# The delta scan without matmuls on constants between TensorE's real ones

## What was changed

The fill matmuls of the scan, their operand `busy`, its memset on VectorE and the PSUM bank `pW` are gone. With the memset, one of the eight signals that the engines wait for at the start of the scan is gone too. The fills of the output stage, a function of the same name there, stay.

```diff
         ones = s_.sb("ones", [P, P])
-        busy = s_.sb("busy", [P, 512], BF16)
...
-        pW = s_.ps("pW")
...
-        CONSTS, CLEARED = 9, 8
+        CONSTS, CLEARED = 9, 7
...
-        FILL_START, FILL_CROSS = 8, 3
-        FILLS, FILLQ = (4, 4, 4, 4, 4, 4, 8, 12), (2, 1, 0, 0, 0, 0, 4, 7)
...
-            def stay_busy(n):
-
-                for _ in range(n):
-                    pe.matmul(pW[:, :], busy[:, 0:P], busy[:, :], start=True, stop=True)
-
             pe.wait_ge(consts, CONSTS)
             pe.wait_ge(cleared, CLEARED)
-            stay_busy(FILL_START)
...
             for p in range(XS):
                 cross(0, p // GR, p % GR)
-                stay_busy(FILL_CROSS)
...
                     if more and p in (1, 3):
                         cross_super(c, p // 2)
-                    stay_busy((FILLQ if is_q(c) else FILLS)[p])
...
-            dve.memset(busy[:, :], 1.0).then_inc(cleared, 1)
             dve.memset(z0[:, :, :], 0.0).then_inc(cleared, 1)
```

## The program it belongs to

```python
def _delta_scan(q, k, v, a, beta):
    def step(S, inp):
        q_t, k_t, v_t, a_t, b_t = inp
        sk = jnp.einsum('ndq,nq->nd', S, k_t)
        err = sk - v_t
        S = S * a_t[:, :, None] - (b_t[:, None] * err)[:, :, None] * k_t[:, None, :]
        o_t = jnp.einsum('ndq,nq->nd', S, q_t)
        return (S, o_t)
    ...
    _, o = lax.scan(step, S0, xs)
```

## Baseline

| | |
|---|---|
| time, median of 3 executions | 1453.28 us (1441.68 to 1492.1) |
| profiled execution, its own time | 1451.32 us |
| its span on the slowest core (core 4) | 1449.4 us |
| spans of the eight cores | 1393.8 to 1449.4 us |
| mean granted TensorE clock, core 4 / core 1 (the shortest span) | 0.841 / 0.891 |
| TensorE busy | 1174.3 us (81%) |
| VectorE busy | 979.0 us (68%) |
| ScalarE busy | 668.8 us (46%) |
| GpSimd busy | 575.9 us (40%) |

### One profiled run, no edit

How to read it: one execution, slowest core, us unless ns; L and a number is a source line. 1 busy time by engine, 2 the same in 40 slices (tenths; PEclk the granted TensorE clock), 3 DMA queues, 4 the chain that set the end, 5 groups by cost and what they waited for, 6 DMA issues and landing times. The chain is left out here.

```text
span 1449.4 us, 17240 instructions; the slowest of 8 cores (1393.8 to 1449.4 us)
## 1 busy us (share of the span) xinstructions
PE 1174.3 (81%) x4549; PEld 698.1 (48%) x4592; DVE 979.0 (68%) x3220; ACT 668.8 (46%) x1730; POOL 575.9 (40%) x667
## 2 busy tenths in 40 slices
PE   2677676799994688889888888898788888648998
PEld 1232232588883144445455554545445545316484
DVE  6999898577674575675587766656877886874100
ACT  8999885466662333333344443333443443313000
POOL 0000000455551741552355344455786696631000
PEclk9777877799997687797799998666997997958888
DMA  3322121157885111111011220101112101008100
GB/s 116 120 84 83 55 80 42 53 183 202 212 225 146 43 66 56 40 37 66 30 67 37 73 74 30 44 30 44 62 42 74 44 31 44 1 1 357 67 0 14
DMA packets 57007, 111.46 MB, mean 77 GB/s; under 512 B 4576, under 2 KB 37696, under 8 KB 52560
## 3 DMA queue, kind: packets, MB, share of 16 engines
q1 hardware_dynamic: 54896, 92.02, 19.4%
q10 hardware_dynamic: 2016, 18.35, 4.3%
HBM read 83.83 MB, written 26.53 MB: 76 GB/s over the span
## 5 line engine op out<-in xcount | busy, mean ns | idle before, releaser
L1263 DVE TENSOR_TENSOR sc_pC<-sc_tmp,sc_pC 128x56 f32<-128x56 f32 (+6 forms) x896 | 162.6, 193 | 13.4
L1239 DVE TENSOR_TENSOR sc_pC<-sc_zt,sc_pC 128x128 f32<-128x128 f32 (+5 forms) x126 | 51.6, 409 | 177.0 <-PE sc_pC L1037 168.5
L1256 DVE TENSOR_TENSOR sc_tmp<-sc_G,sc_pC 128x56 f32<-128x56 f32 (+6 forms) x896 | 157.2, 185 | 12.6
L1075 PE MATMUL sc_pW<-sc_busy 128*128 128x512 bf16 x439 | 132.1, 434 | 26.6 <-DVE sc_S L1326 20.8
L1152 ACT ACTIVATE sc_X<-sc_pX,sc_mask 64x16 f32<-64x16 f32 (+4 forms) x768 | 138.1, 274 | 28.2 <-PE sc_pX L994 27.3
L933 POOL TENSOR_TENSOR sc_S<-sc_S,sc_Ab 128x1024 f32<-128x1024 f32 x28 | 66.3, 2368 | 202.2 <-PE sc_pZ L1020 169.7
L306 ACT ACTIVATE f_lev<-f_m,f_half_of,f_less 128x1024 uint16<-128x1024 int32 (+2 forms) x102 | 137.3, 1455 | 13.6 <-PE f_po L266 6.9
L257 PE MATMUL f_pgu<-f_xnT,f_lev 128*128 128x512 f32 (+1 forms) x176 | 106.3, 772 | 44.2 <-DVE f_lev L363 44.2
L505 POOL TENSOR_TENSOR pr_wl<-ab_w,pr_wh 128x512 fp32r<-128x512 f32 x80 | 103.2, 1301 | 84.8 <-ACT pr_wh L551 84.8
L628 DVE SCALAR_TENSOR_TENSOR pr_y<-pr_pp,pr_cw,pr_y 128x511 f32<-128x511 f32 (+1 forms) x144 | 94.8, 660 | 50.8 <-ACT pr_y L578 47.4
L1037 PE MATMUL sc_pC<-sc_X,sc_wS 64*128 64x128 f32 (+4 forms) x192 | 62.7, 411 | 67.6 <-ACT sc_wS L1194 67.6
(11 more groups left out here) (176 smaller groups left out, 2459.4 us busy)
## 6 DMA issues: line engine op xcount, KB each, us to landing
ab_w<-in_W ACTq DMA_DIRECT2D x14, 1280.0 KB, 6.9
sc_Ab<-al_d SPq DMA_DIRECT2D x14, 1024.0 KB, 4.5
sc_b<-b_d SPq DMA_DIRECT2D x16, 512.0 KB, 5.7
f_idx<-in_idx SPq DMA_DIRECT2D x15, 512.0 KB, 4.2
ou_gu<-gu_d SPq DMA_DIRECT2D x1, 5504.0 KB, 32.9
gu_d<-f_lev SPq DMA_DIRECT2D x10, 512.0 KB, 3.0
k_d<-pr_k SPq DMA_DIRECT2D x4, 1024.0 KB, 5.7
v_d<-pr_v SPq DMA_DIRECT2D x4, 1024.0 KB, 7.5
```

Of the source, the lines that this page charges most:

```text
L1075: pe.matmul(pW[:, :], busy[:, 0:P], busy[:, :], start=True, stop=True)
L1256: dve.tensor_tensor(tmp[g][:, :, 0:m], f, solved(g, c, j)[:, :, s:s + 1].broadcast_to([P, HG, m]), ALU.mult).then_inc(chain[g], 1)
L1263: dve.tensor_tensor(rb, tmp[g][:, :, 0:m], rb, ALU.add).then_inc(chain[g], 1)
```

## A guess before measuring

In the scan, VectorE's chain of small steps was taken to bound at full clock, TensorE at half clock. 1453 - 46 (fills saved) + 57 (clock lost) + 12 (query part) = 1476 us, between 1425 and 1540 in 8 cases of 10.

## Measured

New time over old: 1.062, so slower.

The kernel without the fills takes 1541.84 us (median of four executions, 1528.17 to 1560.79) where the kernel before takes 1469.57 us beside it (1441.68 to 1492.1). The ratio is 1.062, with a 95% interval of 1.0485 to 1.0755: slower by about 6%. Some executions are slowed by a lower clock on the cores of one die, and every ratio here is taken from the others alone, so that this one is not 1541.84 / 1469.57 = 1.049.

The account below looks back on a forecast made before the run.

Parts of the forecast that it names:

- it cannot stay down everywhere: Scan: real work at half clock nearly fills TensorE, so the clock returns; loss put at 0.09 of mean clock.
- the query part: Scan chunks with queries: another 12 us lost, as their matmuls are denser and have few fills to give back.
- the 57 us for the clock: Scan, 790 us: loss from 0.09 less mean clock, as 8% x 0.9 x 790 = 57 us.
- The pace rule: Scan: about 8% of pace for each 0.1 of clock, from VectorE's advance in 50 us at clocks 1.00 and 0.64.
- The saving: Scan: 22% of 439 recorded fills run at half clock on the path, 0.48 us each, 46 us saved.
- The strongest way to the other side: Scan: real work at half clock restores the clock, 46 us come out, 1407 us; faster by over 2% had chance 0.18.

## Review

### Why the prediction was wrong

**The cause.** (A fill is one of the matmuls on constants that were left out; a chunk is one of the scan's 16 stretches of 32 steps; where chunks are given in us, it is the mean of one on eight cores.) The time rose by 6.2% because the scan's real matmuls don't hold TensorE's full clock, and the fills had. Without them the granted clock fell from 0.84 to 0.52 in chunks 1 to 7 and from 0.93 to 0.72 in the query chunks. At the lower clock TensorE's real work sets the pace, and VectorE waits for its corrections: 253.6 us on the slowest core in chunks 1 to 14, 160.5 us before. It was shown by putting back parts. With the fills in the chunks without queries alone (and those ahead of the first chunk), those chunks returned to 51.7 us and the query chunks stayed at 58.7 us; with fills in the query chunks alone, these returned to 52.2 us and the others stayed at 55.7 us. With all fills in place but only eight columns wide, the kernel took 1544.31 us, like the kernel without any (1541.84 us). With 512 columns but only one row, the fills kept their length, and chunks 1 to 7 stayed at a clock of 0.52 all the same.

**The direction was right.** The forecast was 1476 us on 1453, 23 us more. It fell short of 1541.84 us by 66 us, of which 16 lie in the kernel before itself, which took 1469.57 us beside the kernel after. The prediction set time saved at half clock against clock lost, and held the loss to be the greater. It also said that fills at full clock end where TensorE waits for VectorE anyway. The trace after bears this out for the runs of twelve: where one stood, a wait of 1.79 us for VectorE stands.

**The step that failed: "it cannot stay down everywhere, because at half clock the real work alone nearly fills TensorE".** Without fills TensorE was to be 67% busy at full clock, and busier at half clock, which was to bring the clock back; so the loss was put at 0.09 of mean clock over the scan. In fact the clock stayed down nearly everywhere in the first half of the scan, for 300 us on end at 0.50 to 0.52 with TensorE 85% busy, and the loss was 0.32 there and 0.21 in the query chunks. The idea that a busy TensorE calls its clock back is what fell: with fills of full length but on a single row, TensorE was 94% busy and still at 0.50 for 300 us, and the kernel took 1648.4 us. The busy share didn't go with the clock: with full fills, on 128 rows, TensorE was 87% busy in chunks 1 to 7 of the slowest core (293.37 of 336.95 us) and had a clock of 0.88. What it is in the real matmuls that doesn't hold the clock wasn't separated. The Trainium skill, in "TensorE: Matmul & The Clock Gate", Part 1, says that a monitor sets the array's clock to 1.2 or 2.4 GHz by how busy TensorE has recently been. The two levels agree with the trace (0.50 and 1.00). Read with the profile's busy share, the rule doesn't agree: here 94% busy went with the lower level.

**The second mis-sized term: the query part.** The prediction gave it 12 us on top of its share of the 57 us for the clock, without a working. Spread by time and by fills, its sum comes to about 26 + 12 - 9 = 28 us for chunks 8 to 14 (57 us x 358 / 790 us of the scan, and 46 us x 98 / 479 fills), an estimate. Measured were 55 us, 7.8 us in each of the seven. For chunks 1 to 7 the same spreading gives 26 - 30 = -4 us, and 40 us were measured. The query chunks had 14 fills each and a clock of 0.93, and their own matmuls were taken to be dense enough to keep most of it. They kept 0.72. Fills put back there alone brought 0.885 and 52.2 us. Few fills in a chunk were read as fills of little worth, while they worked near full clock and so cost little and held much.

**The pace rule held, as a share of pace.** 8% of pace for 0.1 of clock, worked out from two windows of the kernel before, makes 50.6 us into 50.6 / (1 - 0.08 x 3.2) = 68.0 us at the clock of 0.52 with the fills still in; with one-row fills the chunks took 69.2 us at that clock. Taken as 8% more time instead, as the prediction's sum took it, it gives 50.6 x (1 + 0.08 x 3.2) = 63.6 us. For a small fall of the clock the two are alike; for this one the sum's form would have been too low as well.

**The saving was too small too, and partly made up for it.** 46 us were forecast, for the 22% of the fills that ran at half clock before, at 0.48 us each. With one-row fills the price at half clock was 0.29 us each (44 fills, 12.8 us a chunk), so 0.48 us was too much for one fill. But once the clock is down all of them would run at half clock, and their absence gives back 12.8 of the 18.6 us that the clock costs in each of chunks 1 to 7: 90 of 130 us in these seven alone. This is why a fall of 0.32 in clock costs the chunk only 5.8 us. So the forecast came as near as it did because two terms were both too small and stand against each other, which is luck. The strongest way to the other side, 1407 us by a clock that comes back without fills, didn't occur in any run. The fills were read as ending at 1262 us; the last three end at 1275 us, which changes nothing.

### What to carry to other kernels

Before matmuls on constants are taken out, look at what the clock does where the real work runs alone. Here a high busy share was no sign that the clock would hold: it was 0.50 with TensorE 85% busy on real work, and with TensorE 94% busy when one-row fills were added. Count the fills' price at the clock that they hold, and the loss at the clock that is left without them; the two partly cancel, and the first few fills of a stretch can be worth more than the many that follow (14 in a chunk took its length from 56.4 to 51.4 us; 30 more came to 50.6 us, a step that can't be told from scatter). A fill with fewer columns or rows is to be measured anew: with eight columns, and with one row, the fills kept their places and the clock of these chunks was 0.53 and 0.52.

### What the runs showed of the hardware

- TensorE at 94% busy kept a granted clock of 0.50 for 300 us on the slowest core while the fills in it were 512 columns long but on one row. With fills on 128 rows the chunks 1 to 7 had 0.84 (mean of eight cores), with one row 0.52.
- One-row fills take TensorE as long as those on 128 rows: four in a row took 1.88 us at half clock in that run, and 1.91 us before the change. Some of the one-row fills ran beside 32-row matmuls, as at 624.5 us on the slowest core.
- With fills ahead of the first chunk only, the granted clock was 0.82 at 490 to 500 us, 0.70 in the next 10 us and 0.50 from 510 to 600 us (slowest core).
- Without fills the query chunks ran at a clock of 0.72 and the other chunks at 0.52. What it is in their matmuls that makes this difference wasn't separated.
- Cores that run the same program differ in their granted clock: 0.841 to 0.891 in the profiled execution before, with spans of 1449.4 and 1393.8 us.
